# Operands moved to other SBUF remainders, a second place for x, and a new order between attention and feed-forward

## What was changed

Places: `conv_hi` and `conv_lo`, and `vals_hi` and `vals_lo`, move from remainder 32 to 0; `win_hi` and `win_lo` move to 32. `Y_AT` stays where it was. `conv_rows` moves into the small area. The load of the second x goes ahead of time into the space of `x1`. The bias of the output projection has a semaphore of its own, and the output weights are turned in two groups of four, later in the first step. Where the stages meet, every engine has a new order; the feed-forward loop starts after pair 2 and not after pair 1.

```diff
-SMALL_AT = 16896
-Y_AT = SMALL_AT + 9 * KB
+SMALL_AT = 16512
+Y_AT = 51 * 512
-VALS_AT = WQK_AT + 64 * KB
+VALS_AT = WQK_AT + 64 * KB + 480
...
+    x_second = x1[:, :, :].rearrange("p q j -> p (q j)")
...
-    sb = Place(nc, WV_AT + 12 * KB + 32)
+    sb = Place(nc, WV_AT + 12 * KB)
     conv_hi = sb("conv_hi", [P, 2, PH, BG, GC], F32R)
     conv_lo = sb("conv_lo", [P, 2, PH, BG, GC], F32R)
...
     win = sb("win", [P, 2, BG, NJ + 1])
+    conv_sum = sb("conv_sum", [P, 2, GROUPS, P])
+    sb = Place(nc, WQK_AT + 46 * KB)
     win_hi = sb("win_hi", [P, 2, 2, GROUPS, NJ + 1], F32R)
+    sb = Place(nc, WQK_AT + 55 * KB)
     win_lo = sb("win_lo", [P, 2, 2, GROUPS, NJ + 1], F32R)
-    conv_sum = sb("conv_sum", [P, 2, GROUPS, P])
...
# sync: loads and stores
             def load_x(t, r, c):
+                if isinstance(t, int) and t == 1:
+                    sp.dma_start(x_second, x_rows[t]).then_inc(x_next, 16)
+                    return
...
                     load_x(0, 0, 0)
+                    load_x(1, 0, 1)
...
             load_kernel()
-            store_x1(*pair(LAST - 1, 0))
-            load_residual(*pair(LAST - 1, 1))
             sp.wait_ge(qkv_acc, 6 * QUADS - 2)
             sp.wait_ge(edges, 4)
             load_window(*at(0, 0, 0))
             load_window(*at(0, 0, 1))
+            store_x1(*pair(LAST - 1, 0))
+            load_residual(*pair(LAST - 1, 1))
             store_x1(*pair(LAST - 1, 1))
             load_residual(*pair(LAST, 0))
...
# vector
-            step((QUADS - 1) // 2, 1)
-            cut(*pair(QUADS - 1, 0))
-            softmax(*pair(QUADS - 1, 0))
-            turn_probs(*pair(QUADS - 1, 0))
+            step((QUADS - 1) // 2, 1, True)
+            cut(*pair(LAST, 0))
+            shift(*pair(LAST, 0))
+            add_x(*pair(LAST - 1, 1), (0,))
+            normalise(*pair(LAST, 0))
+            add_x(*pair(LAST - 1, 1), (1,))
             turn_conv(*at(0, 0, 0))
             add_conv_bias(*at(0, 0, 0))
+            turn_probs(*pair(LAST, 0))
...
# tensor
                 if live(q - 1, QUADS):
                     score(*pair(q - 1, 0))
                     score(*pair(q - 1, 1))
+                if live(q, QUADS):
+                    qk_part(q, 1, slot)
                 if isinstance(q, int) and q == 0:
                     turn_wo(0, 1, 2, 3)
-                if live(q, QUADS):
-                    qk_part(q, 1, slot)
...
+                if closing:
+                    score(*pair(q, 0))
+                    score(*pair(q, 1))
                 if live(q - 1, QUADS):
                     project(*pair(q - 1, 1))
...
-            step((QUADS - 1) // 2, 1)
-            score(*pair(QUADS - 1, 0))
-            score(*pair(QUADS - 1, 1))
+            step((QUADS - 1) // 2, 1, True)
             convolve(*at(0, 0, 0))
-            values(*pair(QUADS - 1, 0))
+            convolve(*at(0, 0, 1))
             feed(*at(0, 0, 0))
-            project(*pair(QUADS - 1, 0))
-            convolve(*at(0, 0, 1))
-            values(*pair(QUADS - 1, 1))
+            values(*pair(LAST, 0))
+            convolve(*at(0, 0, 2))
+            project(*pair(LAST, 0))
             feed(*at(0, 0, 1))
-            project(*pair(QUADS - 1, 1))
-            convolve(*at(0, 0, 2))
-            run_steps(pe, next_step, NEXT, NEXT, NEXT_ENDS, NEXT_LAST)
+            values(*pair(LAST, 1))
+            convolve(*at(0, 0, 3))
+            project(*pair(LAST, 1))
+            feed(*at(0, 0, 2))
+            run_steps(pe, next_step, NEXT, NEXT_LOOP, NEXT_ENDS, NEXT_LAST)
```

More of the change, by code:

```diff
@@ L173, in build @@
     scale = sb("scale_sb", [P, 1])
+    conv_rows = sb("conv_rows", [SEQ, GC, TAPS])
     assert sb.next <= Y_AT
@@ L196, in build @@
     wqk_lo = sb("wqk_lo", [P, HC, QK], F32R)
-    assert sb.next == VALS_AT
+    sb = Place(nc, VALS_AT)
     vals_hi = sb("vals_hi", [P, HP, P], F32R)
@@ L215, in build @@
     wo_rows += [sb(f"wo_rows{n}", [P, PART]) for n in range(6, 8)]
+    x_second = x1[:, :, :].rearrange("p q j -> p (q j)")
     sb = Place(nc, CONVW_AT)
-    conv_rows = sb("conv_rows", [SEQ, GC, TAPS])
     conv_pad = sb("conv_pad", [SEQ, CK, GC])
@@ L293, in build @@
     ffn_acc, result_ready = sem("ffn_acc"), sem("result_ready")
+    x_next, bo_in = sem("x_next"), sem("bo_in")
     FIRST, LOOP, ENDS, LAST = -1, 2, QUADS - 2, QUADS - 1
-    NEXT, NEXT_ENDS, NEXT_LAST = 2, PAIRS - 6, PAIRS - 1
+    NEXT, NEXT_LOOP, NEXT_ENDS, NEXT_LAST = 3, 4, PAIRS - 6, PAIRS - 1
     def run_setup(gate, tile, step):
@@ L358, in step @@
                     n, r2, c2 = pair(q + 1 + (e + 1) // 2, (e + 1) % 2)
-                    if live(n):
+                    if live(n) and not (isinstance(n, int) and n == 1):
                         load_x(n, r2, c2)
@@ L456, in _ @@
                 sp.dma_start(wo_rows[n][:, :], wo_phases[n]).then_inc(wo_in, 16)
-            load_small((bo[:, :], b_o.rearrange("(a n) -> a n", a=1).to_broadcast([P, HID]), wo_in),
+            load_small((bo[:, :], b_o.rearrange("(a n) -> a n", a=1).to_broadcast([P, HID]), bo_in),
                        (conv_rows[:, :, :], conv_w, convw_in),
@@ L474, in _ @@
             load_x1(*at(0, 0, 0))
+            load_x1(*at(0, 0, 1))
             load_window(*at(0, 0, 2))
-            store_x1(*pair(QUADS - 1, 0))
-            load_residual(*pair(QUADS - 1, 1))
-            load_x1(*at(0, 0, 1))
+            load_conv_bias(*at(0, 0, 2))
             load_window(*at(0, 0, 3))
-            load_conv_bias(*at(0, 0, 2))
             store_result(*at(0, 0, 0))
-            store_x1(*pair(QUADS - 1, 1))
+            store_x1(*pair(LAST, 0))
+            load_residual(*pair(LAST, 1))
+            load_x1(*at(0, 0, 2))
             load_window(*at(0, 0, 4))
             load_conv_bias(*at(0, 0, 3))
-            load_x1(*at(0, 0, 2))
             store_result(*at(0, 0, 1))
-            run_steps(sp, next_step, NEXT, NEXT, NEXT_ENDS, NEXT_LAST)
+            store_x1(*pair(LAST, 1))
+            load_window(*at(0, 0, 5))
+            load_conv_bias(*at(0, 0, 4))
+            load_x1(*at(0, 0, 3))
+            store_result(*at(0, 0, 2))
+            run_steps(sp, next_step, NEXT, NEXT_LOOP, NEXT_ENDS, NEXT_LAST)
             for c in range(2):
@@ L516, in bias_residual @@
                 if isinstance(t, int) and t == 0:
-                    pool.wait_ge(wo_in, 16 * (PH + 1))
+                    pool.wait_ge(bo_in, 16)
                 pool.wait_ge(res_in, 16 * (t + 1))
@@ L567, in _ @@
             make_signs()
-            bias_residual(*pair(LAST - 1, 1))
             window_low_part(*at(0, 0, 0))
             window_low_part(*at(0, 0, 1))
+            bias_residual(*pair(LAST - 1, 1))
             add_masked(*pair(LAST, 0))
+            conv_low_part(*at(0, 0, 0))
+            window_low_part(*at(0, 0, 2))
+            conv_low_part(*at(0, 0, 1))
+            add_masked(*pair(LAST, 1))
             bias_residual(*pair(LAST, 0))
[L573 to L577, removed]
             window_low_part(*at(0, 0, 3))
             conv_low_part(*at(0, 0, 2))
-            run_steps(pool, next_step, NEXT, NEXT, NEXT_ENDS, NEXT_LAST)
+            bias_residual(*pair(LAST, 1))
+            window_low_part(*at(0, 0, 4))
+            conv_low_part(*at(0, 0, 3))
+            run_steps(pool, next_step, NEXT, NEXT_LOOP, NEXT_ENDS, NEXT_LAST)
         @block.scalar
@@ L629, in high_part, with wo_high_part @@
                     nc.scalar.activation(y_hi[:, slot, :, cols], y_sum[:, :, rows_of(b)], ACT.Copy).then_inc(y_high, 1)
-            def wo_high_part():
-                for n in range(PH):
+            def wo_high_part(*phases):
+                for n in phases:
                     act.wait_ge(wo_turned, n + 1)
@@ L642, in step @@
                 if isinstance(q, int) and q == 0:
-                    wo_high_part()
+                    wo_high_part(0, 1, 2, 3)
                 if live(q + 1, QUADS):
                     high_part(*pair(q + 1, 0), at(r, c, 1)[2])
+                if isinstance(q, int) and q == 0:
+                    wo_high_part(4, 5, 6, 7)
                 if live(q - 1, QUADS):
@@ L688, in _ @@
             values_high_part(*pair(LAST - 1, 0))
-            values_high_part(*pair(LAST - 1, 1))
             window_high_part(*at(0, 0, 0))
             window_high_part(*at(0, 0, 1))
+            values_high_part(*pair(LAST - 1, 1))
             exponent(*pair(LAST, 0))
             conv_high_part(*at(0, 0, 0))
+            window_high_part(*at(0, 0, 2))
+            conv_high_part(*at(0, 0, 1))
+            exponent(*pair(LAST, 1))
             values_high_part(*pair(LAST, 0))
[L695 to L698, removed]
             window_high_part(*at(0, 0, 3))
             conv_high_part(*at(0, 0, 2))
-            run_steps(act, next_step, NEXT, NEXT, NEXT_ENDS, NEXT_LAST)
+            values_high_part(*pair(LAST, 1))
+            window_high_part(*at(0, 0, 4))
+            conv_high_part(*at(0, 0, 3))
```

(59 more changed lines are left out.)

## What the kernel has to compute

```python
# x (128, 64, 1024), cond (128, 128)
att   = softmax(gelu(gelu(cond @ W0 + b0) @ W1 + b1) @ W2 + b2)     # 8 experts
y     = einsum('boi,bih->boh', att @ weight, x) + (att @ bias_k)[:, :, None]
qkv   = y @ w_qkv.T + b_qkv                       # 3 x 512 columns, 8 heads of 64
s     = where(causal, k @ q.T, -10000); a = softmax(s, axis=-2)
x     = x + (a.T @ v) @ w_o.T + b_o               # w_o (1024, 512)
conv  = grouped_conv(x, weight2, taps=9, groups=4, pad=4) + cond @ c_weight.T + fside
x     = x + scale * (conv @ (kernel * 2.0 - 1.0))  # kernel (1024, 1024) of 0 and 1
```

## Where the time went without the edit

| | |
|---|---|
| time, median of 3 runs | 2393.79 us (2389.83 to 2394.34) |
| the profiled execution | 2389.16 us, span 2387.4 us |
| TensorE (PE) busy | 2319.2 us, 97% |
| VectorE, GpSimd, ScalarE busy | 1207.4, 723.7, 326.4 us |
| PE busy, granted clock, 0 to 60 us | 39.4 us; 1.00, then 0.77 in the second half |
| PE busy, granted clock, 230 to 1600 us | 1366.4 of 1370 us, 1.00 |
| PE busy, granted clock, 1680 to 1700 and 1700 to 1720 us | 15.8 and 6.6 of 20 us each, 0.74 and 0.69 |
| PE busy, granted clock, 1800 to 2360 us | 560.0 of 560 us, 1.00 |

### Profiler output for the unedited kernel

The page is one execution under the profiler, slowest core; times in us unless marked ns, Lnnn a source line. Parts: engine busy times, 40 slices in busy tenths (PEclk is TensorE's granted clock), DMA queues, the critical chain, the costliest instruction groups (busy, mean ns, idle before and its releaser), DMA issues.

```text
span 2387.4 us, 52356 instructions
## 1 busy us (share of the span) xinstructions
PE 2319.2 (97%) x21158; PEld 2049.0 (86%) x21158; DVE 1207.4 (51%) x1982; ACT 326.4 (14%) x556; POOL 723.7 (30%) x469
## 2 busy tenths in 40 slices
PE   6999999999999999999999999999589999999999
PEld 5898889988889988899888999888478888888887
DVE  4255544555445555445554455555454454444444
ACT  3101100110100111001100001010112222222221
POOL 1122222222222322222222223223244444444443
PEclk8999999999999999999999999999799999999999
DMA  6121222111221112222112221123255555555554
GB/s 215 60 68 58 73 71 75 67 59 58 86 75 62 64 58 82 66 71 67 58 63 80 76 66 60 57 73 85 69 150 155 162 157 160 157 159 157 161 160 127
DMA packets 156133, 228.44 MB, mean 96 GB/s; under 512 B 27620, under 2 KB 110564, under 8 KB 155876
## 3 DMA queue, kind: packets, MB, share of 16 engines
q1 hardware_dynamic: 155948, 225.50, 30.7%
HBM read 155.96 MB, written 69.47 MB: 94 GB/s over the span
## 4 chain that ended last, share of the span: by engine, by line
PE 95%; DMA 1%; SPq 1%; issue 1%; DVE 1%; POOL 1%; ACT 0%; POOLq 0%; DVEq 0%; ACTq 0%
PE qkv_ps L1070 31%; PE qkv_ps L1210 20%; PE qkv_ps L1080 15%; PE vo_ps L1121 15%; PE y_ps L1193 7%; PE y_ps L1049 3%; PE vo_ps L1110 2%; PE score_ps L1097 1%; POOL conv_lo L553 0%; SPq L383 0%; SPq L325 0%; DMA rows_z<-in_L_attn_w_qkv_dram 0%; PE y_ps L1021 0%; DMA bo_sb<-in_L_attn_b_o_dram 0%; DMA x_res<-in_x_dram 0%
## 5 line engine op out<-in xcount | busy, mean ns | idle before, releaser
L1070 PE MATMUL qkv_ps<-y_hi,wqk_hi 128*128 128x256 f32 x2048 | 583.5, 285 | 3.1 <-DVE qk_t L785 2.6
L1070 PE MATMUL qkv_ps<-y_lo,wqk_hi 128*128 128x256 f32 x2048 | 576.3, 281 | 0.0
L1070 PE MATMUL qkv_ps<-y_hi,wqk_lo 128*128 128x256 f32 x2048 | 575.7, 281 | 0.0
L1210 PE MATMUL qkv_ps<-signs,conv_hi 128*128 128x512 f32 x1024 | 409.2, 400 | 16.1 <-POOL conv_lo L553 16.1
L512 POOL TENSOR_TENSOR y_lo<-y_sum,y_hi 128x512 fp32r<-128x512 f32 x128 | 163.0, 1296 | 814.5 <-ACT y_hi L629 814.5
L1210 PE MATMUL qkv_ps<-signs,conv_lo 128*128 128x512 f32 x1024 | 407.3, 398 | 0.0
L1070 PEld LDWEIGHTS qkv_ps<-y_hi,wqk_hi 128*128 128x128 f32 x2048 | 386.5, 189 | 9.8 <-issue 3.3
L1070 PEld LDWEIGHTS qkv_ps<-y_lo,wqk_hi 128*128 128x128 f32 x2048 | 386.9, 189 | 1.2
L1070 PEld LDWEIGHTS qkv_ps<-y_hi,wqk_lo 128*128 128x128 f32 x2048 | 387.1, 189 | 0.0
L946 DVE SCALAR_TENSOR_TENSOR result<-qkv_ps,scale_sb,x_res 128x512 f32<-128x512 f32 x128 | 146.8, 1149 | 254.9 <-PE qkv_ps L1210 254.9
L1210 PEld LDWEIGHTS qkv_ps<-signs,conv_hi 128*128 128x128 f32 x1024 | 194.4, 190 | 61.8 <-POOL conv_lo L553 10.2
(11 more groups left out here) (133 smaller groups left out, 3029.7 us busy)
## 6 DMA issues: line engine op xcount, KB each, us to landing
x_sb<-in_x_dram SPq DMA_DIRECT2D x64, 512.0 KB, 4.2
x_res<-in_x_dram SPq DMA_DIRECT2D x64, 512.0 KB, 4.6
x_d<-x SPq DMA_DIRECT2D x64, 512.0 KB, 3.0
win<-x_d SPq DMA_DIRECT2D x512, 64.0 KB, 2.9
x_res<-x_d SPq DMA_DIRECT2D x64, 512.0 KB, 4.3
out_dram<-result SPq DMA_DIRECT2D x64, 512.0 KB, 3.0
aggb_sb<-aggb_d SPq DMA_DIRECT2D x64, 64.0 KB, 4.0
convb_sb<-convb_d SPq DMA_DIRECT2D x64, 64.0 KB, 3.6
```

The costliest lines, as they stand in the source:

```text
L1070: last = pe.matmul(qkv_ps[i % 2][:, half * 2 * P:(half + 1) * 2 * P], w[:, h, cols], y[:, slot, h, :], start=(n == 0), stop=(n == 3 * HC - 1))
L1210: last = pe.matmul(ffn_ps[b][:, :], m[:, c, p].rearrange("p g o -> p (g o)"), signs[:, p, b * BANK:(b + 1) * BANK], start=(n == 0), stop=( ...
```

## A guess before measuring

The prediction took TensorE, busy 97% of the span, to set the time. It summed 22 (placement) + 2 (windows) + 38 (stage meeting) + 10 (start) = 72 us gained, hence 2322 us, between 2306 and 2344.

## On the chip

The kernel now needs 2.6% less time.

The changed kernel took 2332.2 us, median of 4 runs (2330.15 to 2333.42), against 2394.07 us before: 0.9744 of the time, 95% interval 0.9727 to 0.9761. The profiled execution took 2333.16 us with a span of 2331.4 us, 56.0 us under the span of before.

A forecast was written before the change was run, and what follows sets the result against it.

The forecast's parts named there:

- the placement of the 512-column operands: In project and feed: operands at remainder 0 as in v_part cut 0.233 us a matmul to 0.227 us, about 22 us.
- the windows: In convolve: with windows at remainder 32, its 0.120 us a matmul should come near qk_part, about 2 us more.
- where the stages meet: From a project's end to a feed: new order, early windows and covered softmaxes remove waits and lowered clock, 38 us gained.
- the start: Second x no longer waits behind the first, 6.9 us; bias and output weights no longer hold the first step; 10 us counted.
- the stretch of 103.8 us: Project's end at 1653.6 us to feed at 1757.4 us: about 52 us matmuls, some 52 us waits and lowered clock.
- What would remain: At the stage meeting: a wait of about 10 us ahead of the first feed, and a little clock.

## Looking back

### Why the prediction was right in direction and size, and where it was off

The prediction was 2322 us (2306 to 2344), from 72 us in four terms: 22 us for the placement of the 512-column operands, 2 us for the windows, 38 us where the stages meet, 10 us at the start. Measured were 2332.2 us, 62 us less than before. The main cause is the new order of the engines' lists where the stages meet: with it TensorE waits 10.8 us there and not 35.1 us, and it is worth 27 to 28 us. The other two are cheaper matmuls (22.2 us) and a shorter start (10.0 us). With the placement of the operands of project and feed alone the kernel took 2369.3 us against 2391.5 us. With the new start and the windows' new place added, and the old order where the stages meet, it took 2359.3 us. The whole change took 2332.2 us. The three parts come to 59 to 60 us, and not to 62 us, as the kernel before had a median of 2391.5 us when these runs were made and of 2394.1 us beside the whole change.

- **The placement of the 512-column operands was right, 22 us forecast and 22.2 us measured.** It was read from one comparison in the trace of before: v_part, with both operands at remainder 0, ran at 0.227 us a matmul, project and feed, 32 bytes apart, at 0.233 us. After the change project takes 5.44 us for 24 matmuls (5.59 before) and feed 7.28 us for 32 (7.46 before). The runs also showed that it is the distance of the two operands: feed kept 7.26 us with both at 32, and took 7.47 us with its stationary operand at 0 and the moving one at 32. A distance of 256 bytes was as good as none (project 5.44 us), 64 and 128 bytes were as bad as 32 (5.60 and 5.59 us). So equal remainders by 512 bytes are enough and not needed; the distance within 256 bytes fits every value tried.
- **What in the chip makes the distance count stays open.** The Trainium skill, in "TensorE: Matmul & The Clock Gate", section "Step-by-step: what each phase is for", says that TensorE reads SBUF by two independent ports, one for the moving operand and one for the weights, and that loading the next weights takes no read bandwidth from the running matmul. Measured here, the relation of the two addresses changes the price of a matmul by about 6 ns, whichever of the two is moved. That would fit two reads that are not wholly without effect on each other, but no run shows that it is the reads that meet.
- **The windows brought nothing, where 2 us were forecast.** A convolve took 2.89 us for 24 matmuls before and 2.87 to 2.89 us after. With the windows left where they had been and only the other operands moved, it took 2.87 us as well. The step that failed was to take a convolve with its windows at remainder 32 for one like qk_part, whose 48 matmuls in a row take 5.68 us, 0.118 us each, against 0.120 us of a convolve before and after. In the code the slices of a window lie 129 floats, 516 bytes, apart from group to group, and start one float further for the second block of taps, so they are not all at remainder 32; that this is the reason was not tried.
- **The meeting of the stages was oversized: 38 us forecast, 25.6 us by the traces and 27 to 28 us by the times.** The step that failed was the sum of the work in the stretch of 103.8 us. It was put at 52 us of matmuls, so 52 us lost; but the feed at its end was that of pair 3 and not of pair 2. The matmuls that PE's timeline of before shows in the stretch (five convolves, three feeds, three projects, a v_part and the small ones) come to about 62 us, one convolve and one feed (2.89 and 7.46 us) more than were counted. So about 41 us were lost. What would remain was put a little low: about 14 us were left to it, and the trace after shows 10.8 us of waits (6.8 us ahead of the first feed, 2.8 and 1.2 us) and about 6 us more that matmuls at a lowered clock took. With 41 us lost and 14 us left the forecast would have been 27 us, and the total 2335 us with the windows at nothing. The total of 2332.2 us lies inside the forecast range because its width of 22 us upwards covered a slip of 10 us.
- **How the meeting gained.** With the old order TensorE waited there 8.8 us for a softmax, 14.9 us for three splits of convolutions, 6.0 us for splits of windows and 5.4 us more: 35.1 us, against 10.8 us with the new one. The engines do the same work; only what stands ahead of it in their lists changed. With the loads of two windows alone put back behind a store and a load, the kernel took 2341.0 us, 8.8 us more: in ScalarE's list the splits of both windows stand ahead of the split of the values that project needed. ScalarE got to the first window after 21.6 us of idle time, at 1645.5 us, and to the values at 1649.1 us and not at 1636.3 us, so project waited 7.4 us. The Trainium skill states, in "TensorE: Matmul & The Clock Gate", section "Architectural detail: the array is 16× 32×32, not 1× 128×128", that ScalarE and VectorE are strict first-in first-out; for ScalarE this run agrees, as the values lay ready at 1636.1 us and were split 13 us later, behind the windows. What else of the new order carries the other two thirds, the lists of the computing engines or the other moves in SyncE's list, was not separated.
- **The clock gave almost nothing back.** TensorE's granted clock is 0.74 between 1650 and 1670 us after the change, and was 0.74 between 1680 and 1700 us and 0.69 in the 20 us behind it before. After the change the first feed, behind its wait, took 10.2 us and not 7.3 us, and the next project 8.6 us and not 5.4 us: about 6 us lost. Before, the first three feeds together lost about 5.5 us and two small products about 1 us. The waits shrank and did not vanish. Behind the wait of 6.8 us the matmuls of the feed began 0.43 us apart, the lower of the clock's two levels (1.2 GHz), where they are 0.23 us apart at the upper one (2.4 GHz).
- **The start was right in size, 10 us forecast and 10.0 us measured, and in part by luck.** The wait of 6.9 us for the second x, that of 2.9 us for the output bias and one of 2.6 us behind the turned output weights are gone. One of 1.6 us for the sum of the first pair came in place of them. From the first mixing of x to the first `score` 12.9 us came off, more than forecast; but that mixing began 3.2 us later, at 44.7 us and not at 41.5 us, and this was not forecast. Its wait for the bias loaded behind the mixing weights was 5.0 us and not 2.6 us; it was 4.3 to 6.0 us in all six kernels with the new start and 2.6 and 3.3 us in the two with the old one. The second x is now loaded ahead of that bias; that this is what delays it was not tried.

What ends the longest wait left is seen in VectorE's timeline of the changed kernel (in brackets the idle time before, and what ended it):

```profile
1650.30 0.71 DVE L953 STREAM_TRANSPOSE conv_sum<-y_ps 128x512 f32<-128x512 f32 x1
1651.62 0.72 DVE L953 STREAM_TRANSPOSE conv_sum<-y_ps 128x512 f32<-128x512 f32 x1 [0.62 <-PE y_ps L1236]
1657.22 1.29 DVE L962 TENSOR_TENSOR conv<-conv_sum,convb_sb 128x512 f32<-128x512 f32 x2 [4.88 <-DMA convb_sb<-convb_d]
```

The first convolution is turned by 1652.3 us and waits 4.9 us for its bias. SyncE's timeline shows the load of that bias behind the store of x1 and the load of a residual, and begun at 1651.3 us:

```profile
1650.41 0.34 SPq L361 DMA_DIRECT2D x_d<-x  x1
1650.80 0.43 SPq L357 DMA_DIRECT2D x_res<-in_x_dram  x1
1651.27 1.24 SPq L398 DMA_DIRECT2D convb_sb<-convb_d  x2
```

An earlier load was not tried.

### What to carry to other kernels

Where TensorE is busy throughout, compare the distance between two starts for matmuls of the same shape: if one line runs 3% faster than another, look at where its operands lie. For 512 float32r columns put the stationary and the moving operand at the same address by remainder of 256 bytes, and for 256 columns keep them 32 bytes apart, until a trace of the kernel at hand says otherwise. Where two stages meet, count the matmuls of the stretch one by one and subtract them from it before calling the rest a loss, and look in each engine's list for work that waits on a late transfer ahead of work that the critical engine needs.

### What the runs showed of the hardware that was not expected

- The matmuls of qk_part, of 256 columns, want the opposite of those of 512. With its weights at the same remainder by 256 bytes as its moving operand, 96 matmuls took 11.71 us, and 11.55 us with 32 bytes between them, 1.7 ns each. Only the weights were moved, and no other distance was tried. Over 6144 matmuls that is 10 us. It accounts, with the 10 us of project at 64 or 128 apart, for the 2351.5 and 2352.1 us of the two kernels that had both, against 2332.2 us.
- With its two operands 256 bytes apart a 512-column matmul cost no more than at equal places (5.44 us for 24 in both cases).
- The price does not depend on which of the two operands is moved: feed took 7.46 us with the stationary one at 32 and 7.47 us with the moving one there.
